# An attention phase whose row of inverse sums reaches all partitions by two DMAs through memory instead of by a product with ones

**Profiler page.** The page is one execution under the profiler, slowest core; times in us unless marked ns, Lnnn a source line. Parts: engine busy times, 40 slices in busy tenths (PEclk is TensorE's granted clock), DMA queues, the critical chain, the costliest instruction groups (busy, mean ns, idle before and its releaser), DMA issues. The chain is left out here.

```text
span 2993.0 us, 71194 instructions
## 1 busy us (share of the span) xinstructions
PE 2598.9 (87%) x23968; PEld 1790.7 (60%) x23968; DVE 2209.8 (74%) x4318; ACT 1853.9 (62%) x3747; POOL 1902.7 (64%) x1944
## 2 busy tenths in 40 slices
PE   7688988988989889889889898877997999999993
PEld 2356666656666566566566665653444676777772
DVE  6388988988988888889889898884775444455452
ACT  1187886887887877878778778780002444454451
POOL 5376876777777777777777777651112566666661
PEclk9889999999999999999999999888998999999996
DMA  5142122122121221221221212225414888888887
GB/s 164 32 113 80 46 76 72 45 74 66 52 72 49 71 69 44 72 76 44 72 67 52 73 48 71 73 82 189 159 55 146 195 203 198 198 190 197 176 190 225
DMA packets 188154, 312.44 MB, mean 104 GB/s; under 512 B 18560, under 2 KB 119808, under 8 KB 181312
## 3 DMA queue, kind: packets, MB, share of 16 engines
q1 hardware_dynamic: 149344, 214.31, 22.1%
q0 software_dynamic: 37632, 91.25, 15.5%
q10 hardware_dynamic: 864, 3.03, 0.3%
HBM read 357.28 MB, written 122.70 MB: 160 GB/s over the span
## 5 line engine op out<-in xcount | busy, mean ns | idle before, releaser
L907 POOL TENSOR_TENSOR a<-a,sign 128x512 f32<-128x512 f32 (+3 forms) x640 | 663.2, 1062 | 266.1 <-ACT a L792 250.4
L711 DVE SCALAR_TENSOR_TENSOR wt_lo<-p_turn,wt_hi 128x512 f16<-128x512 f32 (+3 forms) x640 | 372.9, 605 | 168.7 <-ACT wt_hi L803 165.7
L786 ACT ACTIVATE a<-p_score 128x512 f32<-128x512 f32 (+3 forms) x640 | 361.1, 564 | 121.4 <-PE p_score L538 121.2
L553 PE MATMUL p_turn<-ident_a,a 128*128 128x128 f32 x2176 | 359.0, 285 | 80.8 <-DVE wt_lo L711 64.3
L579 PE MATMUL p_z<-wt_hi,v_hi 128*128 128x128 f16 x2176 | 411.8, 228 | 14.2 <-DVE wt_lo L711 13.9
L579 PE MATMUL p_z<-wt_lo,v_hi 128*128 128x128 f16 x2176 | 411.6, 228 | 0.0
L579 PE MATMUL p_z<-wt_hi,v_lo 128*128 128x128 f16 x2176 | 410.6, 228 | 0.0
L803 ACT ACTIVATE wt_hi<-p_turn 128x512 f16<-128x512 f32 (+3 forms) x640 | 356.1, 575 | 74.4 <-PE p_turn L553 74.4
L553 PEld LDWEIGHTS p_turn<-ident_a,a 128*128 128x128 f32 x2176 | 267.6, 145 | 216.0 <-issue 108.0
L1448 POOL DMA_INDIRECT scratch_sum<-y,tok_at x160 | 253.9, 1587 | 195.8 <-ACT y L1517 121.0
L1478 PE MATMUL p_up<-xd_hi,wd 128*128 128x128 f16 x3840 | 345.1, 221 | 35.5 <-DVE xd_lo L1553 14.2
(11 more groups left out here) (184 smaller groups left out, 6839.9 us busy)
## 6 DMA issues: line engine op xcount, KB each, us to landing
wd<-scratch_wsplit SPq DMA_DIRECT2D x160, 1280.0 KB
we_in<-in_wexp SPq DMA_DIRECT2D x256, 160.0 KB, 2.5
scratch_wsplit<-we SPq DMA_DIRECT2D x256, 160.0 KB, 2.2
scratch_z<-z_half SPq DMA_DIRECT2D x64, 256.0 KB, 2.0
zs<-scratch_z SPq DMA_DIRECT2D x16, 1024.0 KB, 10.9
w_in<-in_wqkv SPq DMA_DIRECT2D x16, 768.0 KB, 4.1
sum<-scratch_sum SPq DMA_DIRECT2D x8, 1024.0 KB, 8.3
scratch_sum<-in_zero SPq DMA_DIRECT2D x18, 256.0 KB, 4.7
```

The costliest lines, as they stand in the source:

```text
L553: last = pe.transpose(p_turn[s][:, j * P:(j + 1) * P], a[i % 4][:, (b + j) * P:(b + j + 1) * P], ident[:, :])
L711: v.scalar_tensor_tensor(wt_lo[p % 2][:, b:b + m, :], p_turn[(bank_no(p) + n) % 2][:, 0:m * P].rearrange("p (j n) -> p j n", j=m), PS, wt_ ...
L786: act.activation(a[i % 4][:, c0:c0 + w], p_score[s][:, 0:w], ACT.Abs, scale=SCORE).then_inc(abs_done, 1)
L907: pool.tensor_tensor(a[i % 4][:, cols], a[i % 4][:, cols], sign[i % 4][:, cols], ALU.mult).then_inc(signed_done, 1)
```

**Old kernel.**

| | before |
|---|---|
| median of 3 runs | 2998.44 us |
| profiled execution | 2994.87 us, span 2993.0 us |
| TensorE busy | 2598.9 us (87%) |
| VectorE busy | 2209.8 us (74%) |
| ScalarE busy | 1853.9 us (62%) |
| GpSimd busy | 1902.7 us (64%) |
| granted TensorE clock, mean | 0.935 |

**Reference program.**

```python
scores = jnp.einsum('bqhd,bkhd->bhqk', q, k) / ATTN_SCALE
scores = jnp.where(causal[None, None], scores, jnp.zeros((), dtype=scores.dtype))
max_v = jnp.max(jnp.abs(scores), axis=-1, keepdims=True)
sgn = jnp.sign(scores)
attn_w = sgn * jnp.exp(sgn * scores - max_v)
attn = attn_w / (jnp.sum(jnp.abs(attn_w), axis=-1, keepdims=True) + 1e-06)
z = jnp.einsum('bkhd,bhqk->bqhd', v, attn)
```

**Patch.** Ahead, the inverses went into a diagonal of 128 x 4 x 128, which a product with a matrix of ones summed over the partitions into the unused bank of p_z; a copy brought it to inv_row. Now SyncE stores the 128 x 4 inverses as a row of 512 in DRAM, element by element, waits for that, and loads the row back to all 128 partitions, into one of two buffers of inv_row. It does so in the step in which the inverses are made, at the end of its work for that step. The factor ZS / PS moves from the diagonal to the operation that reads the values. The constant of ones and its waits go, and TensorE no longer waits for the copy before it starts a group of values.

```diff
@@ -307,7 +307,6 @@
         ps = lambda name, shape: ctx.enter_context(nc.psum_tensor(name, shape, F32))
         sem = lambda name: ctx.enter_context(nc.semaphore(name))
         mask16 = sb("mask16", [P, P], BF16)
-        ones = sb("ones", [P, P])
         by_cos = [sb(f"by_cos{i}", [P, 512]) for i in range(2)]
         by_sin = [sb(f"by_sin{i}", [P, 512]) for i in range(2)]
         q_hi = [sb(f"q_hi{i}", [P, T], F16) for i in range(2)]
@@ -323,8 +322,7 @@
         total = sb("total", [P, 4])
         total_eps = sb("total_eps", [P, 4])
         inv_total = sb("inv_total", [P, 4])
-        diag = sb("diag", [P, 4, P])
-        inv_row = sb("inv_row", [P, 512])
+        inv_row = [sb(f"inv_row{i}", [P, 512]) for i in range(2)]
         wt_hi = [sb(f"wt_hi{i}", [P, NT, P], F16) for i in range(2)]
         wt_lo = [sb(f"wt_lo{i}", [P, NT, P], F16) for i in range(2)]
         z = sb("z", [P, 512])
@@ -336,7 +334,6 @@
         p_proj = ps("p_proj", [P, 512])
         p_z = [ps(f"p_z{i}", [P, 512]) for i in range(2)]
 
-        consts_set = sem("b_consts_set")
         mask_done = sem("mask_done")
         w_loaded = sem("w_loaded")
         bias_scaled = sem("bias_scaled")
@@ -360,9 +357,8 @@
         total_done = sem("total_done")
         eps_added = sem("eps_added")
         inv_done = sem("inv_done")
-        diag_done = sem("diag_done")
-        inv_row_done = sem("inv_row_done")
-        inv_row_copied = sem("inv_row_copied")
+        inv_out = sem("inv_out")
+        inv_row_in = [sem(f"inv_row_in{i}") for i in range(2)]
         wt_turned = sem("wt_turned")
         wt_hi_done = sem("wt_hi_done")
         wt_split = sem("wt_split")
@@ -463,6 +459,16 @@
                 wait(sp, wo_lo_done, i - 2)
                 sp.dma_start(wo_in[:, i % 3, :], d["wo"][:, i, :]).then_inc(wo_loaded[i % 3], 16)
 
+            def row_of_inverses(h, g):
+
+
+                m, row = 4 * h + g, d["inv"][g % 2:g % 2 + 1, :]
+                sp.wait_ge(inv_done, m + 1)
+                sp.dma_start(row.rearrange("a (j p) -> (a p) j", p=P), inv_total[:, :],
+                             allow_slow_non_contiguous=True).then_inc(inv_out, 16)
+                sp.wait_ge(inv_out, 16 * (m + 1))
+                sp.dma_start(inv_row[g % 2][:, :], row.to_broadcast([P, 512])).then_inc(inv_row_in[g % 2], 16)
+
             load_piece(0, 0)
             load_piece(0, 1)
 
@@ -491,6 +497,8 @@
                     sp.wait_ge(z_split, 4 * gh + g + 1)
                     rows = slice(2 * gh, 2 * gh + 2) if isinstance(gh, int) else bass.ds(gh * 2, 2)
                     sp.dma_start(d["z"][GROUPS[g]][:, rows, :], z_half[:, :, :]).then_inc(z_out, 16)
+                if got := group_at(h, i, 2, prev):
+                    row_of_inverses(got[0], got[2])
 
             heads(sp, step)
             for i in range(2):
@@ -554,13 +560,6 @@
                                         ident[:, :])
                 last.then_inc(wt_turned, 1)
 
-            def row_of_inverses(h, g):
-
-                pe.wait_ge(diag_done, 4 * h + g + 1)
-                wait(pe, z_read, 4 * h + g)
-                pe.matmul(p_z[(g + 1) % 2][:, :], ones[:, :], diag[:, :, :].rearrange("p j n -> p (j n)"), start=True,
-                          stop=True).then_inc(inv_row_done, 1)
-
             def values(h, parity, p, quarter):
 
                 i, q = TILES[p], p // 4
@@ -569,7 +568,6 @@
                 if quarter == 0:
                     if p % 4 == 0:
                         wait(pe, z_read, 4 * h + q - 1)
-                        wait(pe, inv_row_copied, 4 * h + q)
                     pe.wait_ge(proj_split, NPB * h + 3 * (i // 4) + 3)
                     pe.wait_ge(wt_split, NBK * h + bank_no(p + 1))
                 b0, m = banks(i)[quarter]
@@ -692,13 +686,8 @@
                 v.wait_ge(total_done, NT * h + 4 * g + 4)
                 v.tensor_scalar(total_eps[:, :], total[:, :], 1e-6, None, ALU.add).then_inc(eps_added, 1)
                 v.wait_ge(eps_added, m + 1)
+                wait(v, inv_out, 16 * m)
                 v.reciprocal(inv_total[:, :], total_eps[:, :]).then_inc(inv_done, 1)
-                v.wait_ge(inv_done, m + 1)
-                wait(v, inv_row_done, m)
-                v.scalar_tensor_tensor(diag[:, :, :],
-                                       ident[:, :].rearrange("p (a n) -> p a n", a=1).to_broadcast([P, 4, P]), ZS / PS,
-                                       inv_total[:, :].rearrange("p (j a) -> p j a", a=1).to_broadcast([P, 4, P]),
-                                       ALU.mult, ALU.mult).then_inc(diag_done, 1)
 
             def low_halves(h, p, which):
                 i = TILES[p]
@@ -715,9 +704,10 @@
             def read_z(h, g):
                 m = 4 * h + g
                 v.wait_ge(pv_done, m + 1)
-                v.wait_ge(inv_row_copied, m + 1)
+                v.wait_ge(inv_row_in[g % 2], 16 * (2 * h + g // 2 + 1))
                 wait(v, z_split, m)
-                v.tensor_tensor(z[:, :], p_z[g % 2][:, :], inv_row[:, :], ALU.mult).then_inc(z_read, 1)
+                v.scalar_tensor_tensor(z[:, :], p_z[g % 2][:, :], ZS / PS, inv_row[g % 2][:, :], ALU.mult,
+                                       ALU.mult).then_inc(z_read, 1)
 
             for k in range(NPB):
                 read_projection(0, 0, k)
@@ -804,12 +794,6 @@
                                    p_turn[(bank_no(p) + n) % 2][:, 0:m * P].rearrange("p (j n) -> p j n", j=m), ACT.Copy,
                                    scale=PS).then_inc(wt_hi_done, 1)
 
-            def copy_inverses(h, g):
-                m = 4 * h + g
-                act.wait_ge(inv_row_done, m + 1)
-                wait(act, z_read, m)
-                act.activation(inv_row[:, :], p_z[(g + 1) % 2][:, :], ACT.Copy).then_inc(inv_row_copied, 1)
-
             def z_high(h, g):
                 m = 4 * h + g
                 act.wait_ge(z_read, m + 1)
@@ -833,8 +817,6 @@
 
             def step(h, parity, i, prev):
                 behind = lagged(h, i, LAG, prev)
-                if got := group_at(h, i, LAG + 1, prev):
-                    copy_inverses(got[0], got[2])
                 if i < NT:
                     abs_and_sign(h, parity, i, (0,))
                 if behind:
@@ -1690,6 +1672,7 @@
     d["out"] = nc.dram_tensor("out_h", [T, D], F32, kind="ExternalOutput").ap()
     d["h"] = nc.dram_tensor("scratch_h", [T, D], F32).ap()
     d["z"] = nc.dram_tensor("scratch_z", [NB, P, 2 * H, 512], F16).ap()
+    d["inv"] = nc.dram_tensor("scratch_inv", [2, 512], F32).ap()
     d["rows"] = nc.dram_tensor("scratch_rows", [T + P, ROW], F32).ap()
     d["wsplit"] = nc.dram_tensor("scratch_wsplit", [E, P, 2 * WCOLS], F16).ap()
     for a in range(2):
```

More of the change, by code:

```diff
@@ L502, in _ @@
         def _(pe):
-            pe.wait_ge(consts_set, 1)
             def project(h, parity, k, quarters):
@@ L601, in step @@
                 score(2)
-                if got := group_at(h, i, LAG, prev):
-                    row_of_inverses(got[0], got[2])
                 fill((0,))
@@ L616, in _ @@
         def _(v):
-            v.memset(ones[:, :], 1.0).then_inc(consts_set, 1)
             v.tensor_scalar(bqk[:, :, :], bqk[:, :, :], WS, None, ALU.mult).then_inc(bias_scaled, 1)
             v.wait_ge(bias_scaled, 1)
-            v.wait_ge(consts_set, 1)
             def w_low(n):
```

**After the run.** Slower: a run takes 1.2% more time than it did.

| | before | changed |
|---|---|---|
| median | 2991.74 us (2983.03 to 3003.57, 4 runs) | 3028.73 us (3023.09 to 3035.80, 4 runs) |
| ratio to before | | 1.0122, 95% interval 1.0075 to 1.0170 |
| span of the profiled execution | 2993.0 us | 3021.3 us |
| TensorE / VectorE / ScalarE / GpSimd busy | 2598.9 / 2209.8 / 1853.9 / 1902.7 us | 2525.0 / 2143.5 / 1815.1 / 1870.9 us |
| granted TensorE clock, mean | 0.935 | 0.938 |

The four runs before are the three of the table further up and one more, so their median is 2991.74 us here. The kernel got slower by 1.2%, though TensorE has 74 us less to do, VectorE 66 us and ScalarE 39 us. The last multiplication that reads the values starts at 2022.6 us before and at 2052.1 us after, 29.5 us later, and the span is 28.3 us longer: all of it arises in the attention phase.

What follows compares the result with a forecast made beforehand. The prediction took no single engine as the whole attention bound, with TensorE and VectorE fullest. It counted 60% of TensorE's 102 us, about 61 us, and nothing for the transfers: 2998 - 61 = about 2938 us, range 2902 to 2976.

Steps and rivals of the forecast that it cites:

- should arrive in time: Store and broadcast load of the inverses' row: some 10 us for both, while the row is needed about 20 us later.
- fetched hardly later: SyncE's queue: held for the store, but waits 5 us each for GpSimd's pieces, so expert-weight pieces come hardly later.
- the direction of what was removed: Attention steps, 64 groups: removing diagonal, product and copy from the fullest engines should shorten them; faster by over 1%, chance 0.80.
- the saving, 61 us forecast: Attention phase: time gained from removing diagonal, product and copy, about 61 us of 2998.
- I count 60% of the 102: Attention phase: of 102 us if TensorE were the bound, part becomes waits for GpSimd and ScalarE, leaving about 61 us.
- the time of the small store: SyncE's queue, 512 four-byte elements: no such row on the page; store and broadcast load together put at some 10 us.
- some 10 us for both: SyncE's queue: assumed time of element store plus 256 KB broadcast load, set against 160 KB transfers landing in 2.5 us.
- the strongest way to the other side: SyncE held by the store, late expert weights stall ScalarE 2 us per group beyond the saving: about 3065 us; slower, 0.07.

**Why the prediction was wrong.**

Forecast was 2938 us, faster by 2%; measured 3028.73 us, slower by 1.2%.

**The main cause: a store of 512 elements of four bytes.** With the same 2 KB stored as 128 runs of 16 bytes, and all else as in the changed kernel, it took 2890.38 us, ratio 0.9634 (0.9616 to 0.9652) to before, in place of 1.0122. So the form of this one store costs 4.9% of the time, some 146 us, and turned a gain of 3.7% into a loss of 1.2%. The forecast put both transfers at nothing: they "should arrive in time", and pieces of the expert weights would be "fetched hardly later". That is the step that failed. Measured, the transfers cost 144 us: 1.0122 with them, 0.9643 (0.9624 to 0.9663) without. (In the run with the 128 runs of 16 bytes the inverses stand in the row in another order; the work and the bytes are the same.)

**Right: the direction of what was removed.** With the diagonal, the product and the copy gone and no transfer in their place, the kernel took 2890.51 us, ratio 0.9643.

**Wrong in size: the saving, 61 us forecast and about 107 measured.** The term that was mis-sized is "I count 60% of the 102": that discount rested on no row. The 102 us were TensorE's 1.29 us of product and 0.30 us of wait for the diagonal, 64 times. That the saving came so near to 102 is in part luck. In the two profiled executions the span fell by 109 us. TensorE's busy time fell by 100.5 us of these (2598.9 to 2498.4), 82 us the product and 18 us other matmuls that became faster, which the sum left out; its idle time fell by only 9 us, though the wait for the diagonal alone had been 20 us. From 1000 to 1400 us the granted clock, a mean between its levels of 1.2 and 2.4 GHz, was 0.97 in that run for 0.94 before. GpSimd's product of weights and signs, whose code is the same, fell from 1062 to 1025 ns, 24 us over 640 of them; what that gave was not measured. VectorE lost 1.24 us and ScalarE 0.59 us at the same place; that this is why no other engine took over is argued and not tested.

**Wrong: the time of the small store.** The forecast took "some 10 us for both" transfers from a transfer of 160 KB that lands in 2.5 us. The store alone holds SyncE for 8.3 us in the median (7.5 to 10.5), the load lands in 4.7 us, 13.0 us together, and VectorE waits 58.4 us in 22 places for a late row. Bytes don't set it, and the engines' work on the packets doesn't either: the DMA engines are busy for 7% and then 0% of two stretches of 3.5 us during one such store. All its packets begin within 1.3 us of its issue, and it is reported as landed some 6.6 us after the last of them. As 128 runs of 16 bytes it held SyncE for 1.5 us in the median. The Trainium skill ("DMA: Bandwidth & Descriptors", section "Rules for kernel authors") says that a strided last dimension becomes one descriptor per element and should be made contiguous; the traces agree, where the element store is 512 packets of four bytes in each group and the other 128 of 16 bytes.

**Wrong: "fetched hardly later".** The forecast took SyncE's waits for GpSimd's pieces, 1007.7 us in 199 waits, as 5 us to spare in each. That is a mean over very unequal steps. In the kernel before, the stores of 256 pieces start 1.4 to 12.2 us apart, and 78 of the 255 intervals are shorter than 5 us. At a change of heads three of them are:

```profile
1100.30 0.56 SPq L457 DMA_DIRECT2D scratch_wsplit<-we  x1
...
1104.91 0.55 SPq L457 DMA_DIRECT2D scratch_wsplit<-we  x1
...
1108.88 0.56 SPq L457 DMA_DIRECT2D scratch_wsplit<-we  x1
```

A hold of 8 us is nearly as long as two such intervals. Holding SyncE for 4.4 us with hardly any traffic cost 9 us over the whole kernel, holding it for 7.5 to 7.9 us cost 49 us. ScalarE, which splits the pieces in program order between its attention work, waited 62.0 us for them in the one and 118.6 us in the other, and 212.2 us in the changed kernel.

**Missed altogether: the store slows transfers that don't wait for it.** With both transfers kept and no wait between them the kernel took 2967.43 us, 76 us over the one without, and in 11 of 256 places SyncE was stopped for 2.8 to 6.7 us in the issue of a piece that takes 0.47 us otherwise. With the element store issued by ScalarE on its own queue, one step later, it was no better but worse, 3041.78 us: pieces issued within 8 us after an element store landed after 7.25 us in the median, the others after 2.4 us. The Trainium skill ("DMA: Bandwidth & Descriptors", section "Issuing engines are not separate DMA queues") says that DMAs of all queues run on the same 16 DMA engines and interleave; this run agrees in so far as a store on one queue slows transfers on another. It isn't a lack of room on the engines that the traces show, since they were busy for 7% and 0% during the store looked at; by what the store slows the others stays open.

**The chain, then, as the waits of the traces give it:** the element store holds SyncE for about 8.3 us and slows what runs beside it; pieces of the expert weights come late; ScalarE stalls for 171 us more than before; its signs come late, TensorE waits 104 us more for them, and this eats the 107 us and 37 us beyond. The forecast had named this as the strongest way to the other side, at 2 us a group and 3065 us, and gave it 7%: it priced the unknown transfer by the only ones that it had, which were 80 times larger but made of long runs.

**Open.** Of the 144 us (ratio 1.0122 less 0.9643) that the transfers cost, 76 come without SyncE's wait; by difference, the other 68 go with the wait and what it makes late, the pieces and the row. A hold nearly as long (7.5 us in the median for 8.3) with hardly any traffic costs 49 us, but how the hold, the late row and the slowed transfers add up was not separated. Whether the number of the elements, their four bytes, or the closeness of their addresses makes the store slow was not tried either.

**What to carry to other kernels.**

A store of many single elements isn't priced by its bytes or by the landing time of a large transfer: it held its queue for 8.3 us here for 2 KB, and slowed the transfers of other queues too. Store what each partition has as one run, and let the load or the reader put it in order, before comparing a way through memory with a way over the engines. Slack on an in-order queue is read at the shortest step that it serves, not from the mean of its waits; here a hold of 4.4 us was nearly free and one of 7.5 us was not. And when the two fullest engines lose work at the same place, the whole busy time of the fuller one's part can come back, as the 82 us of the product did here.

**What the hardware showed that was not expected.**

- 512 elements of four bytes: 8.3 us in the median (7.5 to 10.5) from the issue of the store to the issue that waited for it, with the DMA engines at 7% and 0% of their time in between in the place looked at; 128 runs of 16 bytes with the same bytes: 1.5 us (1.4 to 3.1); one run of 16 bytes: 0.9 to 1.0 us (five in 4.46 us, eight in 7.87 us).
- In that place 6.6 us come after the store's last packet: 528 packets of four bytes, at most 9 ns each, began within 0.4 us, and the DMA engines did nothing else until the issue that waited.
- Transfers of 160 KB issued on another queue within 8 us after such an element store landed after 7.25 us in the median, the others in the same kernel after 2.4 us.
- Issuing a transfer can stop the issuing queue itself: 3.96 and 4.18 us for a piece in place of 0.47 us, with element stores on the same or on another queue. Of 256 such issues, 11 and 24 took more than 2 us in these two kernels; in the kernel before none did, and the longest took 1.66 us.
- GpSimd's products of up to 128x512 took 1062 ns in the mean with VectorE's 64 diagonals in the kernel and 1025 ns without, in the changed kernel too. That the one causes the other was not tried.
- From 1000 to 1400 us the granted clock was 0.94 before and 0.97 without the product and the transfers, at nearly the same busy time of TensorE (360.02 and 355.60 of 400 us); in the changed kernel, also without the product but with TensorE busy for only 338.69 us, it was 0.94.
